# Level weights in four quarters, the end of the level pass by 512 columns, and the operands of T made during the pass

## What was changed

- The level weights are made in four quarters of eight tiles. VectorE's first part (`bounded`) of the next quarter goes ahead of its second part (`weighted`) of this one, ScalarE does an exponential per quarter, and PE waits per quarter. PE clears the sums without waiting for weights.
- At the end of the pass each bank of 512 columns is copied (all by ScalarE), cleaned, gathered by PE and added to `acc6` by itself, over rings of four buffers.
- The class factors (`cls`, `rem`, `pow2`, `wm4`) are made after the last quarter of the weights. `hT` is loaded a second time, to `hT2`, ahead of the level pass; GpSimd makes the row halves `hTs` and `gwb` from there during the pass. ScalarE no longer makes the high halves.
- GpSimd fills `acc6` with zeros instead of VectorE.
- PE starts on `T` after the last addition to `acc6`, once `hT` is loaded, and no longer waits for `kr16`. Several buffers lie at other addresses.

```diff
+        lvU = sb("lvU", [P, QT * HEADS, KL], F32, 144)
+        lvW = sb("lvW", [P, QT * HEADS, KL], F32, 146)
+        lvE = [sb(f"lvE{i}", [P, QT * HEADS, KL], F32, 148 + 2 * i) for i in range(2)]
+        lvP = [sb(f"lvP{i}", [P, QT * HEADS, KL], F32, 152 + 2 * i) for i in range(2)]
+            sp.wait_ge(frac_ok, 1)
+            sp.dma_start(hT2[:, :], hT_d).then_inc(th_in, 16)
+            sp.dma_start(gw[:, :], a["gatW"]).then_inc(th_in, 16)
...
             sp.wait_ge(lv_all, groups)
             sp.dma_start(hT[:, :], hT_d).then_inc(th_in, 16)
-            sp.dma_start(gw[:, :], a["gatW"]).then_inc(th_in, 16)
...
+            pool.memset(acc6[:, :], 0.0).then_inc(range_g, 1)
+
+            pool.wait_ge(th_in, 32)
+            pool.wait_ge(lv_w, NT // QT)
+            pool.tensor_copy(gwb[0][:, :], gw[:, :]).then_inc(th_hi, 1)
             pool.wait_ge(th_hi, 1)
             pool.tensor_tensor(gwb[1][:, :], gw[:, :], gwb[0][:, :], ALU.subtract).then_inc(th_lo, 1)
...
+            pool.tensor_copy(hTs[0][:, :], hT2[:, :]).then_inc(th_hi, 1)
             pool.wait_ge(th_hi, 2)
-            pool.tensor_tensor(hTs[1][:, :], hT[:, :], hTs[0][:, :], ALU.subtract).then_inc(th_lo, 1)
+            pool.tensor_tensor(hTs[1][:, :], hT2[:, :], hTs[0][:, :], ALU.subtract).then_inc(th_lo, 1)
...
+                def exponent(sign_cap, sign_exp):
+                    for k in range(NT // QT):
+                        act.wait_ge(sign_cap, 4 * g + k + 1)
+                        nc.scalar.activation(lvE[k % 2][:, :, :], lvE[k % 2][:, :, :], ACT.Exp,
+                                             scale=LEVEL * LN2).then_inc(sign_exp, 1)
+
+                exponent(lv_cap, lv_exp)
+                act.wait_ge(frac_ok, g + 2)
+                nc.scalar.activation(pow2[:, :], rem[:, :], ACT.Exp, scale=LEVEL * LN2).then_inc(wm_ok, 1)
                 with act.If(nsign == 2):
-                    act.wait_ge(ly_cap, g + 1)
-                    nc.scalar.activation(lvE[:, :, :], lvE[:, :, :], ACT.Exp, scale=LEVEL * LN2).then_inc(ly_exp, 1)
+                    exponent(ly_cap, ly_exp)
                 act.wait_ge(lv_all, g + 1)
-                nc.scalar.activation(lsum[:, 0:N // 2], flat[:, 0:N // 2], ACT.Copy).then_inc(lv_copied, 1)
-
-
-            act.wait_ge(frac_ok, 2)
-            nc.scalar.activation(pow2[:, :], rem[:, :], ACT.Exp, scale=LEVEL * LN2).then_inc(wm_ok, 1)
-            act.wait_ge(th_in, 32)
-            nc.scalar.activation(gwb[0][:, :], gw[:, :], ACT.Copy).then_inc(th_hi, 1)
-            nc.scalar.activation(hTs[0][:, :], hT[:, :], ACT.Copy).then_inc(th_hi, 1)
+                for q in range(NC):
+                    if q >= 4:
+                        act.wait_ge(lv_sel, NC * g + q - 3)
+                    nc.scalar.activation(lsr[q % 4][:, :], psum[:, q, :], ACT.Copy).then_inc(lv_copied, 1)
...
-                pe.wait_ge(lv_w, g + 1)
-                pe.wait_ge(lv_ind, 3 * g + 1)
+                pe.wait_ge(lv_ind, 24 * g + 1)
...
+                    if t % QT == 0:
+                        pe.wait_ge(lv_w, 4 * g + t // QT + 1)
...
-            pe.wait_ge(kr_ok, 1)
+                    pe.wait_ge(lv_ind, 24 * g + (3 * q + 2 if q else 3))
+                    nc.tensor.matmul(psum[0:6, q, :], selC[:, :], lir[q % 4][:, :], start=True, stop=False)
+                    nc.tensor.matmul(psum[0:6, q, :], selD, lsr[q % 4][:, :], start=False,
+                                     stop=True).then_inc(lv_sel, 1)
+
+
+            pe.wait_ge(lv_ind, 24 * groups + 1)
+            nc.tensor.matmul(psum[:, 0, 0:1], zero[:, 0:P], zero[:, 0:1], start=True, stop=True)
             pe.wait_ge(th_lo, 2)
+            pe.wait_ge(th_in, 48)
...
-            c.link(V.memset(acc6[:, :], 0.0))
...
+            def level_weights(l, sg, g, cap, exp, last):
+                rows = QT * HEADS
+                wide = [P, rows, KL]
+
+                def bounded(k):
+                    th = slice(sg * NT * HEADS + k * rows, sg * NT * HEADS + (k + 1) * rows)
+                    l.link(V.tensor_tensor(lvU[:, :, :], dpt[:, th].unsqueeze(2).to_broadcast(wide),
+                                           lev[:, :].unsqueeze(1).to_broadcast(wide), ALU.add))
+                    V.tensor_scalar(lvE[k % 2][:, :, :], lvU[:, :, :], 0.0, None, ALU.min).then_inc(cap, 1)
+                    l.link(V.tensor_scalar(lvP[k % 2][:, :, :], lvU[:, :, :], 0.0, POISON, ALU.is_gt, ALU.mult))
+                    dve.wait_ge(cap, 4 * g + k + 1)
+
+                def weighted(k):
+                    th = slice(sg * NT * HEADS + k * rows, sg * NT * HEADS + (k + 1) * rows)
+                    high = lw[:, QT * k:QT * k + QT, 0:PART]
+                    dve.wait_ge(exp, 4 * g + k + 1)
+                    if k:
+                        dve.wait_ge(last, 4 * g + k)
+                    l.link(V.tensor_tensor(lvW[:, :, :], lvE[k % 2][:, :, :],
+                                           wm[:, th].unsqueeze(2).to_broadcast(wide), ALU.mult))
+                    l.link(V.tensor_tensor(lvW[:, :, :], lvW[:, :, :], lvP[k % 2][:, :, :], ALU.add))
+                    W = lvW[:, :, :].rearrange("p (t h) k -> p t (h k)", h=HEADS)
+                    PZ = lvP[k % 2][:, :, :].rearrange("p (t h) k -> p t (h k)", h=HEADS)
+                    l.link(V.tensor_copy(high, W))
+                    l.link(V.tensor_tensor(W, W, high, ALU.subtract))
+                    V.tensor_tensor(lw[:, QT * k:QT * k + QT, PART:2 * PART], W, PZ, ALU.add).then_inc(last, 1)
+
+                bounded(0)
+                for k in range(NT // QT):
+                    if k + 1 < NT // QT:
+                        bounded(k + 1)
+                    weighted(k)
 
             with dve.Fori(0, groups) as g:
                 l = Chain(dve, dve_lv, g * LVSTEPS)
-                level_weights(l, 0, lv_cap, lv_exp, g + 1, lv_w)
+                level_weights(l, 0, g, lv_cap, lv_exp, lv_w)
+                dve.wait_ge(lv_w, 4 * g + 4)
+                l.link(V.tensor_scalar(cls[:, :], dpt[:, :], 63.0 / 128.0, ROUND, ALU.add, ALU.add))
+                l.link(V.tensor_scalar(cls[:, :], cls[:, :], -ROUND, None, ALU.add))
+                V.tensor_tensor(rem[:, :], dpt[:, :], cls[:, :], ALU.subtract).then_inc(frac_ok, 1)
+                dve.wait_ge(wm_ok, g + 2)
+                l.link(V.tensor_scalar(cls[:, :], cls[:, :], STEP, SHIFT, ALU.mult, ALU.add))
+                l.link(V.memset(wm4[:, :, :], 1.0))
+                V.tensor_tensor(wm4[:, :, 0:HEADS], wm[:, :].rearrange("p (t h) -> p t h", h=HEADS),
+                                pow2[:, :].rearrange("p (t h) -> p t h", h=HEADS), ALU.mult).then_inc(dve_lv, 1)
+                l.n += 1
...
+                def cleaned(q):
+                    dve.wait_ge(lv_copied, NC * g + q + 1)
+                    V.tensor_scalar(lir[q % 4][:, :], lsr[q % 4][:, :], CLEAN, None, ALU.is_lt).then_inc(lv_ind, 1)
+                    V.scalar_tensor_tensor(out=lsr[q % 4][:, :], in0=lsr[q % 4][:, :], scalar=CLEAN,
+                                           in1=lsr[q % 4][:, :], op0=ALU.is_lt, op1=ALU.mult).then_inc(lv_ind, 1)
+
+                def gathered(q):
+                    c_q = slice(q * CH, (q + 1) * CH)
+                    dve.wait_ge(lv_sel, NC * g + q + 1)
+                    V.tensor_tensor(acc6[:, c_q], acc6[:, c_q], psum[0:6, q, :], ALU.add).then_inc(lv_ind, 1)
+
+                cleaned(0)
+                for q in range(1, NC):
+                    cleaned(q)
+                    gathered(q - 1)
+                gathered(NC - 1)
+                dve.wait_ge(lv_ind, 24 * g + 25)
                 assert l.n == LVSTEPS, l.n
             V.tensor_scalar(kr16[:, :], acc6[:, :], -1.0, 30000.0, ALU.add, ALU.min).then_inc(kr_ok, 1)
...
```

More of the change, by code:

```diff
@@ L31 @@
 TPB = RB // P
+QT = 8
 LEVEL = 64
@@ L135, in build @@
         f6 = sb("f6", [P, 2, NT * HEADS], F32, 150)
[L136 to L139, removed]
+        lvU = sb("lvU", [P, QT * HEADS, KL], F32, 144)
+        lvW = sb("lvW", [P, QT * HEADS, KL], F32, 146)
+        lvE = [sb(f"lvE{i}", [P, QT * HEADS, KL], F32, 148 + 2 * i) for i in range(2)]
+        lvP = [sb(f"lvP{i}", [P, QT * HEADS, KL], F32, 152 + 2 * i) for i in range(2)]
+        rem = sb("rem", [P, 2 * NT * HEADS], F32, 200.75)
         lw = sb("lw", [P, NT, P], BF16, 176)
-        lsum = sb("lsum", [P, N], F32, 144)
-        lind = sb("lind", [P, N], BF16, 160)
+        lsr = [sb(f"lsr{i}", [P, CH], F32, 144 + 2 * i) for i in range(4)]
+        lir = [sb(f"lir{i}", [P, CH], BF16, 152 + i) for i in range(4)]
         acc6 = sb("acc6", [6, N], F32, 184)
@@ L145, in build @@
         den96 = sb("den96", [96, P], F32, 152)
[L146 to L153, removed]
+        pow2 = sb("pow2", [P, 2 * NT * HEADS], BF16, 159)
+        cls = sb("cls", [P, 2 * NT * HEADS], F32, 200)
+        wm4 = sb("wm4", [P, 2 * NT, HEADS + 1], F32, 200.75)
+        hT2 = sb("hT2", [P, N], F32, 128)
+        gw = sb("gw", [P, HEADS * P], F32, 156)
```

(55 more changed lines are left out.)

## The program it belongs to

```python
def _gat_head(h, node_adj, edge_adj, W, a):
    hW = h @ W
    hp = (node_adj > 0).astype(hW.dtype) @ hW
    hm = (node_adj < 0).astype(hW.dtype) @ hW
    e_plus = jax.nn.leaky_relu(jnp.concatenate([hp, hm], axis=1) @ a, ALPHA)[:, 0]
    e_minus = jax.nn.leaky_relu(jnp.concatenate([hm, hp], axis=1) @ a, ALPHA)[:, 0]
    att = jnp.where(edge_adj > 0, e_plus[None, :], NEG_INF)
    att = jnp.where(edge_adj < 0, e_minus[None, :], att)
    att = jax.nn.softmax(att, axis=1)
    return att * edge_adj @ hW
...
edge_support = _gat_head(h, node_adj_norm, edge_adj_norm, gat_W[0], gat_a[0])
for i in range(1, HEADS):
    edge_support = edge_support + _gat_head(h, node_adj_norm, edge_adj_norm, gat_W[i], gat_a[i])
edge_support = edge_support / HEADS
```

## Where the time went without the edit

| what | value |
|---|---|
| time, median of 3 runs | 2136.78 us (2134.64 to 2138.09) |
| time of the profiled execution | 2138.74 us |
| its span in the profile | 2136.9 us |
| PE busy, share of the span | 1820.7 us, 85% |
| VectorE (DVE) busy | 1638.0 us, 77% |
| ScalarE (ACT) busy | 1337.7 us, 63% |
| GpSimd (POOL) busy | 202.8 us, 9% |

### Its profile

One profiled execution on the slowest core, in us unless ns is written; L12 is line 12 of the kernel. 1 busy time (PEld: TensorE's weight loads), 2 busy tenths in 40 slices (PEclk: granted clock), 3 DMA queues, 4 the chain that ended last, 5 costly groups with the idle time before them and its releaser, 6 DMA issues.

```text
span 2136.9 us, 27970 instructions
## 1 busy us (share of the span) xinstructions
PE 1820.7 (85%) x8984; PEld 878.2 (41%) x9133; DVE 1638.0 (77%) x1349; ACT 1337.7 (63%) x1419; POOL 202.8 (9%) x154
## 2 busy tenths in 40 slices
PE   2511755899999999999998799999998989997997
PEld 2511312344444444444444544444445334455443
DVE  6545137788898989998857577878776989866998
ACT  4765014788788788788534455555545877645785
POOL 0000010100010101100244000000004930000000
PEclk7555878899999999999998799999998999997999
DMA  8995024454544544544430211111002059932321
GB/s 337 406 429 176 1 95 183 166 154 148 174 152 149 175 149 151 173 148 154 156 128 0 74 47 40 49 39 49 20 21 118 0 201 429 419 129 77 113 98 69
DMA packets 70063, 309.67 MB, mean 145 GB/s; under 512 B 12902, under 2 KB 13382, under 8 KB 60246
## 3 DMA queue, kind: packets, MB, share of 16 engines
q1 hardware_dynamic: 69996, 308.78, 40.3%
HBM read 295.78 MB, written 12.98 MB: 144 GB/s over the span
## 4 chain that ended last, share of the span: by engine, by line
PE 51%; DVE 3%; ACT 2%; issue 2%; POOL 1%; ACTq 0%; DVEq 0%; POOLq 0%
PE psum L957 13%; PE psum L969 12%; PE psum L1042 8%; PE psum L906 7%; PE psum L1020 2%; PE psum L930 1%; PE psum L932 1%; PE psum L777 1%; PE psum L772 1%; PE psum L944 1%; PE psum L783 1%; DVE prod L1495 1%; PE psum L934 1%; PE psum L935 1%; PE psum L982 0%
## 5 line engine op out<-in xcount | busy, mean ns | idle before, releaser
L605 ACT ACTIVATE ss<-KR,dpt 128x1024 bf16<-128x1024 int16 x384 | 413.0, 1138 | 111.8 <-DVE pl L1332 111.1
L906 PE MATMUL psum<-ph,Tt 128*128 128x512 bf16 x1503 | 411.8, 381 | 8.3 <-DVE pl L1332 6.6
L681 ACT ACTIVATE hid<-psum,fB 128x1024 f32<-128x1024 f32 x208 | 227.3, 1112 | 184.2 <-PE psum L957 184.2
L957 PE MATMUL psum<-hTp,fW 128*128 (+1 forms) x1202 | 285.3, 383 | 11.6 <-ACT hid L681 3.8
L969 PE MATMUL psum<-hidp,fW 128*128 128x512 bf16 x1241 | 279.4, 379 | 2.3 <-DVEq L1461 1.9
L1329 DVE TENSOR_TENSOR ph<-ss,Ahi 128x3072 bf16<-128x3072 bf16 x128 | 228.2, 1783 | 59.4 <-PE psum L906 59.3
L1439 DVE TENSOR_TENSOR hidp<-hid,hidp 128x1024 bf16<-128x1024 f32 x208 | 245.5, 1222 | 26.6 <-ACT hidp L675 25.9
L906 PEld LDWEIGHTS psum<-ph,Tt 128*128 128x128 bf16 x1536 | 150.3, 98 | 190.6 <-issue 7.5
L1332 DVE TENSOR_TENSOR pl<-ss,Alo 128x3072 bf16<-128x3072 bf16 x128 | 227.7, 1779 | 0.0
L906 PE MATMUL psum<-pl,Tt 128*128 128x512 bf16 x753 | 226.1, 380 | 0.8
L957 PEld LDWEIGHTS psum<-hTp,fW 128*128 128x128 bf16 x1248 | 117.1, 98 | 169.0 <-ACT hid L681 32.1
(11 more groups left out here) (230 smaller groups left out, 2103.3 us busy)
## 6 DMA issues: line engine op xcount, KB each, us to landing
Ar<-in_adjT SPq DMA_DIRECT2D x32, 2048.0 KB, 13.2
Ab<-in_adjT SPq DMA_DIRECT2D x128, 512.0 KB, 4.2
A<-in_adjT SPq DMA_DIRECT2D x32, 2048.0 KB, 10.5
Tt<-T_d SPq DMA_DIRECT2D x128, 256.0 KB, 2.6
mB<-mk_d SPq DMA_DIRECT2D x64, 512.0 KB, 3.7
T_d<-tb SPq DMA_DIRECT2D x32, 256.0 KB, 2.0
RD<-rden_d SPq DMA_DIRECT2D x12, 512.0 KB, 6.7
fWs<-in_W SPq DMA_DIRECT2D x2, 2304.0 KB, 15.8
```

The costliest lines, as they stand in the source:

```text
L605: last = nc.scalar.activation(ss[s % 2][:, h, :], KR[:, h, rb * RB:(rb + 1) * RB], ACT.Sigmoid, scale=STEP, bias=dpt[:, ds(t * HEADS + h, 1)])
L681: nc.scalar.activation(hid[j % HB][:, :], flat[:, j % 2 * CW:j % 2 * CW + CW], func, bias=fB1[:, j:j + 1]).then_inc(act_done[k], 1)
L906: last = nc.tensor.matmul(psum[:, 2 * h + q, :], Tt[s % AS][:, h, w, :], mv[:, q * CH:(q + 1) * CH], start=fresh and k == 0, stop=False, s ...
L957: last = nc.tensor.matmul(psum[:, j % 2 * 2 + b, :], fW[0][x][:, j * P:(j + 1) * P], hTp[y][:, ds(q * CW + b * CH, CH)], start=(w == 0), s ...
```

## Forecast, written ahead of the run

The prediction took a serial chain from level weights through matmuls, compare values and T to attention as the bound. Gains of 16 (start), 7.5 (end) and 4.5 us (T) sum to 28 us, giving 2108.5 us, between 2098 and 2119.

## On the chip

New time over old: 0.9869, so faster.

The changed kernel takes 2107.57 us, the median of four runs (2105.27 to 2110.51), against 2135.71 us for the kernel before, timed beside it. The ratio is 0.9869, with a 95% interval of 0.9849 to 0.9889. The profiled execution took 2109.81 us, with a span of 2108.0 us.

What follows compares the result with a forecast made beforehand.

Steps and rivals of the forecast that it cites:

- Its frame: Range reduction to T tiles: level matmuls, compare values, T and attention wait serially, so shortening this chain should shorten the time.
- The start: Zero fill of acc6 to first level matmul, 24.2 us before: level matmuls begin about 17 us earlier, about 16 us gained.
- The step that failed: Before the level matmuls: the 3.47 us zero fill of acc6 simply leaves VectorE, with no cost there named.
- The quarters themselves: Before the first level matmul: two `bounded` and one `weighted` at a quarter of 2.26 us passes, with overhead, 5.5 us.
- The lower clock: Level matmuls: they take the same 55.4 us, perhaps 1 us more at the lower clock.
- The feared half clock through the whole pass: Level matmuls: waits between quarters keep the clock at half, adding 55 us, about 2164 us; slower given chance 0.03.
- The end of the pass: Last level matmul to end of kr16: 26.7 us becomes about 19 us by 512-column chunks, some 7.5 us gained.
- The T tiles: Behind kr16: T starts early, its fifth tile waits for a buffer until about 16.5 us; 4.5 us gained, not 13.
- when the transfer ends: Load of KR: moves at about 400 GB/s until some 15 us behind kr16.
- why the stores wait: T tiles: stores of T follow the load of KR in the same queue, so the fifth tile waits for a buffer.

## Looking back

### Why the prediction was right, and where it was only right in sum

The prediction was 2108.5 us, and 2107.57 us was measured. Its frame held. The work from the range reduction through level weights, level matmuls, compare values and T tiles is one serial chain, and what shortens it shortens the kernel: in six kernels with one edit each, the time differed from the changed kernel's as the chain did, to within 2.6 us. The chain fell by 28.3 us, from 167.27 to 138.95 us, and the time by 28.1 us. That is the main cause of the outcome, and its largest part is that PE begins on the first quarter of the weights: with PE made to wait for all four quarters, and nothing else changed, the chain was 13.2 us longer and the kernel took 2123.38 us.

The terms of the sum were less good than the sum; their errors cancelled.

- **The start was put at 17 us earlier level matmuls; it was 14.2.** The step that failed was that the fill, once on GpSimd, costs VectorE nothing. A copy of 21 columns on VectorE beside it took 2.99 us instead of 0.18 and ended 0.03 us after GpSimd's fill, so of the fill's 3.47 us, and 0.9 us of idle time that had stood ahead of it, only 1.55 came out of the stretch up to the first pass over the weights. With GpSimd's fill moved behind the weights, and nothing else changed, the copy took 0.18 us again and the first level matmul came 2.8 us earlier. Two operations on a single column took 0.15 us each inside the fill, as before, so not everything on VectorE is held. The Trainium skill, "SBUF — State Buffer", section "Who interferes with whom", says that GpSimd and a VectorE copy in its two-port mode exclude each other for a whole instruction; this trace agrees, with 2.99 us against 0.18, though it does not show the copy's mode. The quarters themselves were priced at 5.5 us and took 6.7 us from the first pass to the first level matmul: a quarter of a 2.26 us pass took 0.68 us, not 0.57.
- **The lower clock was put at 1 us; it cost 2.3.** In the kernel before, the clearing matmuls ran into the level matmuls without a break, and the clock had risen when these began. Now PE clears, idles for 3.1 us until the first quarter is there, and the granted clock is 0.50 in the clearing, in the gap and in the first 4.6 us of the level matmuls; the first 64 matmuls took 16.20 us, each later 64 took 13.97. The feared half clock through the whole pass, priced at 55 us, did not come: from 216.5 us on the clock was 1.00, and the later quarters were ready long before PE came to them (the second at 216.7 us, needed at 228.0).
- **The end of the pass was put at 7.5 us; it gave 9.9.** The mechanism was right and the size off: a block of 512 columns cost 1.53 us, not 1.75. The prediction's own terms add up to 18.8 us and so to 7.9 us gained; 16.8 us was measured. With the end put back to one piece for all 4096 columns, from the last level matmul to the compare values (kr16) it took 27.5 us instead of 16.8, and the kernel took 2117.73 us.
- **The T tiles were put at 4.5 us; they gave 6.5.** It was right that T would start early, run out of buffers, and wait for the transfer of KR: the fifth tile waited 10.1 us. With 0.25 MB of KR loaded instead of 3 MB (the rest left out, so the attention weights are not those of the reference) the same link took 42.7 us instead of 50.1 and the kernel 2101.09 us. So the earlier start of T was worth 13.9 us without that transfer (56.6 to 42.7 us), of which 7.4 us went back into the wait.

  Two steps were wrong. The first is when the transfer ends. It was taken to end 15 us behind kr16 in the kernel before. That is a misreading of its row of 3.5 us slices, which has 400 GB/s in the slice that ends at 322.0 us and 5 GB/s in the next; slices of 2 us agree, so it ended 11.5 us behind kr16. The fifth tile was put at 16.5 us behind kr16 and came at 14.9. That this is near is luck: the end was put 3.5 us too late, and from there to the fifth tile 1.5 us was allowed where it came to 3.4, if the transfer lasts as long beside the stores as alone.

  The second is why the stores wait. They were thought to stand behind KR in one queue; with KR issued by ScalarE, through a queue of its own, the first four stores still took 7.0 to 8.8 us to land (10.5 to 10.6 in one queue), the fifth tile waited until 14.3 us behind kr16, and the kernel took 2108.19 us. The transfer holds the stores in either queue. By what means it does, large packets ahead of small ones or plain lack of bandwidth, was not tested.

Start and clock together gave 11.9 us where 16 were forecast, the end and T together 16.4 where 12 were.

What stays open: how early the row halves must be made. With GpSimd begun on them behind the level pass, the kernel took 2116.09 us; the first T matmul came 14.9 us further behind the range reduction than in the changed kernel, and the chain was 6.3 us longer. A start some 6 us later, which the transfer of KR might have hidden, was not reached, for GpSimd paused 7.36 us between its first two operations there.

### What to carry to other kernels

On a serial chain, start the consumer on the first part of its input and finish the producer's output in parts; then look at what the earlier start collides with, for here a transfer that used to run in a gap took half of the T stage's gain back. Work moved to GpSimd is off VectorE's list, but not always off its path: look at what VectorE does during it. When a forecast hits, compare it term by term, because a right sum can hide wrong terms.

### What was not expected of the hardware

- A fill of 3.5 us by GpSimd made a VectorE copy of 0.18 us last 2.99 us, and, moved to another place, a VectorE operation of 0.26 us last 3.53 us. Two operations on one column passed inside the fill in 0.15 us each.
- Beside a transfer of 3 MB, stores of 0.25 MB took 10.5 to 10.6 us to land from the same queue and 7.0 to 8.8 us from another; with 0.25 MB in place of the 3 MB they took 2.0 to 3.0 us.
- GpSimd paused 6.7 to 7.6 us between its cast of `gwb` and the subtraction behind it, in the changed kernel and in all six experiments, with no releaser in the profile. During the level pass that costs nothing; with the row halves begun behind the level pass it stood in the chain. The Trainium skill, "GPSIMD Engine Reference", section "Instruction dispatch", tells of some 6 us, with no instruction to be seen, at the first call of newly loaded code; whether this pause is that, no run here shows.
- A break of 3.1 us behind 3.2 us of matmuls, all at the lower clock, was followed by 4.6 us more of matmuls at the lower clock. The first 64 level matmuls took 16.20 us there, and 15.33 to 16.47 us in five kernels with breaks of 3.0 to 3.5 us. With PE made to wait for all quarters, a break of 16.3 us, they took 16.01 us, about the same.
